# Gated cross-attention with a routed expert layer, eight cores: head keys 120 columns apart, the second norm in another PSUM bank, the gathers issued at other points

## The chip, the cores and the metric

The kernel runs on all eight cores of one Trainium2 chip, eight of the 64 batch entries on each, with no traffic between cores. A time is the device time of the slowest core in microseconds (us). In the profile PE is the tensor engine, PEld its weight loads, DVE the vector engine, ACT the scalar engine, POOL GpSimd and SP the queue that starts most transfers.

## The reference

```python
x = x + jnp.tanh(g_xattn[0]) * attention(ctx, _layernorm(x), ctx, mask, Wk, bk, Wq, bq, Wv, bv, Wo, bo)
x = x + jnp.tanh(g_ffn[0]) * experts(_layernorm(x), w_router, w_fc, w_gate, w_proj)
```

There are 256 tokens (T) and 120 context keys (S2) per entry, 256 channels, 16 heads of 16. The attention is `softmax(q k^T / 4)` over keys that are both allowed by the mask and not later than the token, times the values, times Wo. The expert layer takes a softmax over 16 router logits, sends each token to its two best experts (32 slots per expert and entry; later tokens are dropped), computes `silu(x Wg) * (x Wf)` times Wproj, and adds the two results weighted by their probabilities. All is fp32.

## The kernel before

The instruction order of each engine is written out by hand and engines wait on counted semaphores, so an instruction that waits holds all that stands behind it on its engine. The loop `step(b)` runs over the eight entries; in step b the engines do the maxima and scores of entry b, the end of the attention of entry b-1 (Wo, residual, second layer norm), and the keys, queries and values of entry b+1, whose normed input xn was made in the step before. Steps 4 to 7 also hold the routing of the first four entries. After the loop the expert layer runs in two groups of four entries (`dispatch`, `hidden`, `outputs`).

Products of q and k keep fp32 precision by splitting each operand into a high and a low part next to each other: a head's 16 channels become 64 rows, two heads make a block of 128 rows. `kbd` (128 rows, 16 heads, SP2 = 128 columns a head) holds each head's 120 keys in the rows of that head and zeros in the other's, so one product of 128 x 256 columns gives two heads. `maxima` fills a bank of PSUM with four heads in three products: a mask product of 512 columns (bf16, L1203), which adds a large negative number to forbidden keys, and two products of q and kbd of 256 columns each (fp32r, L1207); I call the three a unit, and there are eight in a step. The padding columns 120 to 127 hold zeros in kbd and -1 in `maskneg`. DVE takes the maximum of the 120 columns of each head (L738), ACT then takes exponentials of scores computed afresh with the maxima subtracted (L1232, L1233, 256 columns, keys on the 120 partitions).

PE's order in a step is: two units; `turn_inputs` (transposes of xn, L1136, into ps_in0); `heads_turned`; two units; `project_kv`; two units; `turn_heads` (L1264) and half of `project_q`; two units; `attend` (the output projection, L1271); `shifts`; the rest of `project_q`; `scores`; `turn_normed` (transposes of the second norm xn2, L1279); `turn_k` (transposes of the new keys, L1173); `values` of the first eight heads (L1248, into ps_out0); `turn_q` of the first 128 tokens (L1185, into ps_in0 and ps_in1); `values` of the other eight heads; `turn_q` of the other tokens. In step 4 the router's logits (L1288) stand before the first `values`.

`turn_normed(b)` runs in step b+1 and writes the bank `norm_bank(b)`: ps_out0, or ps_in0 for b = 6. ACT copies that bank out (`norm_turned`, L545) after its last exponential. As `values` writes ps_out0 too, it waits for this copy. ps_in0 is also written by `project_kv`; DVE reads the result there in `bias_k` and `bias_v`.

DVE's order in a step is: maxima 0, 1; `low_inputs`; maxima 2, 3; `heads_normed`; `bias_k`, `bias_v`; maxima 4 to 7; `split_k`; `residual` (L812), which waits for `attend`, and the moments; `bias_q`; `norm_again` (xn2); `split_q`; `moments_in`; `turn_k`; `norm_in` (xn for two entries on, L706), which PE's next `turn_inputs` waits for. In step 5 `choose_first` follows, in step 6 `choose_second`.

The results of the first five entries of the expert layer go to DRAM and come back by token through indirect transfers that POOL issues, four per entry (`gather(n)`, L404); `add_rows(n)` on DVE adds them. The last three entries are collected on PE with weight tables that POOL scales (`weigh(m)`, L391) and PE turns (`turn_weights(m)`, L1365). POOL's order at the end is: gather 0, weigh 0, gather 1, weigh 1, weigh 2, gather 2 (after `hidden` has done gf4), gather 3 (after gf7), gather 4 (after its rows are in DRAM). After the loop `kbd`'s memory is used again for collection tables, `kbd_rows`.

Of the kernel before, what the change touches and what calls it, by code (L numbers as in the profile page):

```python
# [22 lines left out]
F32 = mybir.dt.float32  # L23
F32R = mybir.dt.float32r
# [9 lines left out]
B, T, C, S2, H = ROWS // CORES, 256, 256, 120, 16  # L34
P = 128
# [6 lines left out]
GROUPS = B // GB  # L42
QK = 4 * HD
HP = P // QK
NBLK = H // HP
SP2 = 128
MH = 8
BIG = float(2 ** 30)
EPS = 1e-5
# [3 lines left out]
LAST = B - 1  # L53
GATHERED = 5
# [17 lines left out]
def build(nc, x, ctx_in, mask, g_x, g_f, Wk, bk, Wq, bq, Wv, bv, Wo, bo, w_r, w_fc, w_gate, w_proj,  # L72
          c_ident, c_upper, c_causal, c_iota, c_first, c_shift, out):
    st = ExitStack()
    with st:
        def sb(name, shape, dt=F32):
            return st.enter_context(nc.sbuf_tensor(name, shape, dt))
# [4 lines left out]
        def steps(name, names):  # L82
            return Steps(sem(name), names.split())
# [12 lines left out]
        bigident = sb("bigident", [P, P], BF16)  # L96
# [24 lines left out]
        qscale = sb("qscale", [P, 2, TT])  # L121
        maskneg = sb("maskneg", [P, 2, TT, SP2], BF16)
        shiftq = sb("shiftq", [P, 2, TT, H // MH, P], F32R)
# [7 lines left out]
        qf, y = rows_qy[:, 0], rows_qy[:, 1]  # L131
        qcat = sb("qcat", [P, TT, H, 4, HD], F32R)
        qT = sb("qT", [P, NBLK, T], F32R)
        kbd = sb("kbd", [P, H, SP2], F32R)
        work = sb("work", [P, H * T])
        pT = work[:, :].rearrange("p (h t) -> p h t", h=H)
        yu = sb("yu", [P, H // 4, T])
# [31 lines left out]
        flat_rows = lambda a, n: a[:, :, :].rearrange("p a b -> p (a b)") if n == 2 else a[:, :, :, :].rearrange("p a b c -> p (a b c)")  # L169
# [3 lines left out]
        disp = [by_expert(qcat_rows[:, j]) for j in range(2)]  # L173
        comb = [by_expert(xn2[:, 2 * m:2 * m + 2].rearrange("p b t c -> p (b t c)")) for m in range(COLLECTED - 1)]
        comb.append(by_expert(biases[:, :, :].rearrange("p j c -> p (j c)")))
        kbd_rows = flat_rows(kbd, 2)
        combT = ([qT[:, 0:QCH], qT[:, QCH:2 * QCH]],
                 [chunks(kbd_rows[:, half * SLOTS * TT:(half + 1) * SLOTS * TT]) for half in range(2)],
                [chunks(xh[:, 2 * half:2 * half + 2].rearrange("p b t c -> p (b t c)")) for half in range(2)])
# [8 lines left out]
        x2T = [half[:, s * CC * T:(s + 1) * CC * T].rearrange("p (c t) -> p c t", c=CC) for half in x2T_rows for s in range(2)]  # L188
# [4 lines left out]
        ps = {f: [st.enter_context(nc.psum_tensor(f"ps_{f}{j}", [P, 512], F32)) for j in range(2)]  # L193
              for f in ("in", "max", "score", "out")}
        score_banks = ps["score"] + ps["max"]
        rank_bank = (ps["in"][1], ps["score"][0])
        norm_bank = lambda b: ps["in"][0] if b == LAST - 1 else ps["out"][0]
        slot_banks = (ps["in"], ps["max"])
        hidden_banks = ps["score"] + ps["in"]
        collect_banks = ps["in"] + ps["score"][:1]  # L200
# [11 lines left out]
        gps_c = steps("gps_c", "ones scales zeros k_lo q_lo v_lo")  # L212
# [10 lines left out]
        dve_v = steps("dve_v", "v")  # L223
# [10 lines left out]
        act_d = steps("act_d", "yu0 yu1 yT x2T")  # L234
# [14 lines left out]
        pe_m = steps("pe_m", " ".join(f"ds{b}0 ds{b}1" for b in range(GB)) + " " + of_pairs("gf"))  # L249

        pe_o = steps("pe_o", "pj0 pj1")
# [77 lines left out]
        def _(gp):  # L329
# [57 lines left out]
            def weigh(m):  # L387

                gp.wait_ge(dve_x.sem, dve_x.upto("take", m))
                for t in range(TT):  # L390
                    ins = nc.gpsimd.tensor_tensor(comb[m][:, t], comb[m][:, t], pk[:, t, GB - COLLECTED + m, :].unsqueeze(2)  # L391
                                                  .broadcast_to([P, E, CAP]), ALU.mult)
                ins.then_inc(gps_m.sem, 1)

            def gather(n):

                g, b, rows = n // GB, n % GB, gathered[n % ROWS_KEPT]
                gp.wait_ge(dve_t.sem, dve_t.upto("idx", g))
                gp.wait_ge(staged_out[n % STAGED], 16 * (n // STAGED + 1))
                if n >= ROWS_KEPT:  # L400
                    gp.wait_ge(dve_g.sem, dve_g.upto("fin", n - ROWS_KEPT))
                for t in range(TT):
                    for k in range(K):
                        nc.gpsimd.indirect_dma_start(rows[:, k, t, :], None, in_dram[n][:, :], bass.IndirectOffsetOnAxis(  # L404
                            ap=idx[:, g, t, k, b:b + 1], axis=0)).then_inc(rows_in[n % ROWS_KEPT], 16)
# [23 lines left out]
            nc.gpsimd.memset(vext[:, :, :, HD + 1:2 * HD], 0.0)  # L429
            nc.gpsimd.memset(vext[:, :, :, HD:HD + 1], 1.0)  # L430
            nc.gpsimd.memset(wr[:, :, E:2 * E], 0.0)
            nc.gpsimd.memset(kbd[:, :, :].bitcast(F32), 0.0)
            nc.gpsimd.memset(maskneg[:, :, :, S2:SP2], -1.0).then_inc(gps_c.sem, 1)
            scale_in(0)
            gp.wait_ge(causal_in, 16 * len(CAUSAL))
            allowed(0)
# [19 lines left out]
            gp.wait_ge(pe_m.sem, pe_m.upto(f"ds{GB - 1}{CC - 1}", GROUPS - 1))  # L456
            gather(1)
            weigh(1)
            weigh(2)
            gp.wait_ge(pe_m.sem, pe_m.upto("gf4", GROUPS - 1))  # L460
            gather(2)
            gp.wait_ge(pe_m.sem, pe_m.upto("gf7", GROUPS - 1))
            gather(3)
            gather(GB)

        @block.scalar
# [223 lines left out]
        def _(dve):  # L690
# [41 lines left out]
            def maxima(b, units):  # L732

                s = b % 2
                for u in units:
                    t, quad = divmod(u, 4)
                    dve.wait_ge(pe_b.sem, pe_b.upto(f"max{u}", b))
                    V.tensor_reduce(shiftq[:, s, t, quad // 2, 4 * (quad % 2):4 * (quad % 2) + 4],  # L738
                                    ps["max"][u % 2][:, :].rearrange("p (h k) -> p h k", h=4)[:, :, 0:S2],
                                    AX, ALU.max).then_inc(dve_b.sem, 1)  # L740

            def low_inputs(b):
# [252 lines left out]
            def step(b):  # L995
                prev, cur, nxt, nxt2 = b >= 1, b < B, b + 1 < B, b + 2 < B
                if cur:
                    maxima(b, (0, 1))
# [5 lines left out]
                if cur:  # L1004
                    maxima(b, (2, 3))
# [109 lines left out]
        def _(pe):  # L1115
            mm, tr = nc.tensor.matmul, nc.tensor.transpose
# [60 lines left out]
            def turn_q(b, t):  # L1177
                pe.wait_ge(dve_a.sem, dve_a.upto(f"qlo{t}", b))
                if b:
                    pe.wait_ge(dve_v.sem, dve_v.upto("v", b))  # L1180
                for f in range(2):
                    if t:
                        pe.wait_ge(act_a.sem, act_a.upto(f"qT0{'ab'[f]}", b))
                    for g in range(4):
                        ins = tr(ps["in"][f][:, g * P:(g + 1) * P].bitcast(F32R),  # L1185
                                 flat(qcat[:, t])[:, (4 * f + g) * P:(4 * f + g + 1) * P], ident_r[:, :])
                    ins.then_inc(pe_a.sem, 1)

            def maxima(b, units):

                s = b % 2
                pe.wait_ge(gps_r.sem, gps_r.upto("maskneg", b))
                pe.wait_ge(dve_k.sem, dve_k.upto("kTb", b))
                for u in units:
                    t, quad = divmod(u, 4)
                    bank = ps["max"][u % 2]
                    if quad == 0:
                        pe.wait_ge(act_a.sem, act_a.upto(f"qT{t}b", b))
                    if u >= 2:
                        pe.wait_ge(dve_b.sem, dve_b.upto(f"max{u - 2}", b))  # L1200
                    elif b >= 1:
                        pe.wait_ge(act_s.sem, act_s.upto(f"e{6 + u}", b - 1))
                    mm(bank[:, :].rearrange("p (h k) -> p h k", h=4), bigident[:, :],  # L1203
                       maskneg[:, s, t, :].unsqueeze(1).broadcast_to([P, 4, SP2]), start=True, stop=False)
                    for p in range(2):
                        g = 2 * quad + p
                        ins = mm(bank[:, p * 2 * SP2:(p + 1) * 2 * SP2], qT[:, g, t * P:(t + 1) * P],  # L1207
                                 kbd[:, HP * g:HP * (g + 1), :].rearrange("p h k -> p (h k)"), start=False, stop=p == 1)
                    ins.then_inc(pe_b.sem, 1)
# [26 lines left out]
            def values(b, f):  # L1236

                for g in (2 * f, 2 * f + 1):
                    bank = ps["out"][f]
                    if g == 0 and 1 <= b < LAST:  # L1240
                        pe.wait_ge(act_d.sem, act_d.upto("x2T", b - 1))
                    if g == 2 and b >= 1:
                        pe.wait_ge(dve_d.sem, dve_d.upto("x1", b - 1))
                    if g == 2 and b == GB:
                        pe.wait_ge(dve_gl.sem, dve_gl.upto("glog", 0))
                    pe.wait_ge(act_s.sem, act_s.upto(f"e{2 * g + 1}", b))
                    for j in range(4):
                        ins = mm(bank[32 * j:32 * (j + 1), (g % 2) * T:(g % 2 + 1) * T], vext[:, b % 2, 4 * g + j, :],  # L1248
                                 pT[0:S2, 4 * g + j, :], start=True, stop=True)
                    if g % 2:  # L1250
                        ins.then_inc(pe_d.sem, 1)
# [22 lines left out]

            def turn_normed(b):
                pe.wait_ge(dve_d.sem, dve_d.upto("xn2", b))
                for c in range(CC):
                    for t in range(TT):
                        ins = tr(norm_bank(b)[:, c * T + t * P:c * T + (t + 1) * P], xn2[:, b % GB, t, c * P:(c + 1) * P],  # L1279
                                 ident[:, :])  # L1280
                ins.then_inc(pe_d.sem, 1)
# [117 lines left out]
            def step(b):  # L1399
# [34 lines left out]
                if nxt:  # L1434
                    turn_q(b + 1, 0)
# [107 lines left out]
```

## Time and profile before

| | before |
|---|---|
| median of 3 runs | 269.58 us (268.84 to 271.26) |
| profiled execution | 268.11 us |
| its span, slowest core (5) | 266.3 us |
| spans of the eight cores | 261.3 to 266.3 us |
| PE, DVE, ACT, POOL busy | 90%, 77%, 49%, 36% |

The span runs from the first to the last instruction of the slowest core; the execution's own time is 1.8 us longer. Times in the rows below count from the start of the span. Matmul ends are modelled, so the duration of one matmul contains its way through the array, and successive matmuls overlap; the distance between two starts is the better measure of their pace. The number in square brackets at the end of a timeline row is the idle time before it and what ended it. Steps of the loop start at 20.4, 40.9, 61.3, 81.0, 100.8, 121.5, 141.3 and 162.1 us.

### The profile page before, as it was taken

How to read it: one execution, taken by the hardware profiler on the slowest of the kernel's cores; microseconds unless marked ns; L12 is line 12 of the kernel's file. 1: busy time of each engine (PE TensorE's matmuls, PEld its weight loads, DVE VectorE, ACT ScalarE, POOL GpSimd, SP SyncE). 2: the span in 40 equal slices, each digit the busy share in tenths (PEclk: the TensorE clock that was granted, in tenths of full speed). 3: DMA queues.
4: the chain of work that ended last, by engine and by line, in shares of the span. 5: the costliest groups of instructions: out<-in, count | busy, mean ns of one | idle time of the engine just before them, and what ended most of it. 6: DMA issues, size and time to landing. Idle time of an engine off the chain costs nothing. (4 is left out here: it accounts for less than half of the span.)

```text
span 266.3 us, 5277 instructions; the slowest of 8 cores (261.3 to 266.3 us)
## 1 busy us (share of the span) xinstructions
PE 240.2 (90%) x2035; PEld 197.5 (74%) x2035; DVE 204.9 (77%) x471; ACT 131.0 (49%) x263; POOL 96.5 (36%) x144
## 2 busy tenths in 40 slices
PE   5957799989999999999998999899999898996892
PEld 1745688968978978978976877778888476983772
DVE  2198888879898899897899896755578894844955
ACT  2363194485495495485394294275244453233410
POOL 5455352145146145144145030000134078664320
PEclk9998999999999999999999999999999999999998
DMA  6750374712623713003000000000000374223645
GB/s 144 192 143 0 65 193 104 191 55 62 171 68 62 188 52 60 5 0 56 12 0 1 2 0 2 0 2 0 0 2 0 116 184 137 42 81 117 142 99 197
DMA packets 24823, 19.64 MB, mean 74 GB/s; under 512 B 4192, under 2 KB 24032, under 8 KB 24800
## 3 DMA queue, kind: packets, MB, share of 16 engines
q1 hardware_dynamic: 18896, 13.42, 18.6%
q10 hardware_dynamic: 4944, 3.28, 5.9%
q0 software_dynamic: 960, 2.62, 4.3%
q8 instruction: 16, 0.26, 0.4%
q14 instruction: 7, 0.06, 0.1%
HBM read 14.60 MB, written 4.72 MB: 73 GB/s over the span
## 5 line engine op out<-in xcount | busy, mean ns | idle before, releaser
L738 DVE TENSOR_REDUCE shiftq<-ps_max 128x4 fp32r<-128x480 f32 x64 | 39.0, 651 | 7.9 <-PE ps_max L1207 7.8
L1207 PE MATMUL ps_max<-kbd,qT 128*128 128x256 f32 x128 | 34.6, 381 | 0.0
L378 POOL TENSOR_TENSOR veps<-mv,epst 128x2 f32<-128x2 f32 x8 | 1.6, 195 | 75.4 <-DVE mv L701 75.4
L1203 PE MATMUL ps_max<-maskneg,bigident 128*128 128x512 bf16 x64 | 25.3, 395 | 2.0 <-DVE shiftq L738 2.0
L1207 PEld LDWEIGHTS ps_max<-kbd,qT 128*128 128x128 f32 x128 | 25.4, 199 | 2.1 <-issue 0.3
L518 ACT ACTIVATE work<-ps_score 120x512 f32<-120x512 f32 x32 | 17.5, 610 | 6.6 <-PE ps_score L1233 6.6
L1384 PE MATMUL ps_out<-wp,hid 128*32 128x256 f32 x256 | 15.8, 383 | 4.4 <-DVE th L947 2.4
L1248 PE MATMUL ps_out<-work,vext 120*32 120x256 f32 x256 | 16.9, 384 | 2.5 <-ACT staged L545 1.9
L1185 PEld LDWEIGHTS ps_in<-ident_r,qcat 128*128 128x128 f32 x128 | 11.7, 139 | 8.7 <-issue 4.5
L531 ACT CAST qT<-ps_in 128x512 fp32r<-128x512 f32 x32 | 17.3, 598 | 1.2 <-PE ps_in L1185 1.2
L518 ACT ACTIVATE work<-ps_max 120x512 f32<-120x512 f32 x32 | 17.7, 625 | 0.0
L1232 PE MATMUL ps_score<-qT,kbd 128*120 128x256 f32 x64 | 16.2, 288 | 0.6 <-ACT shiftT L513 0.6
L1232 PE MATMUL ps_max<-qT,kbd 128*120 128x256 f32 x64 | 16.5, 292 | 0.0
L1185 PE MATMUL ps_in<-ident_r,qcat 128*128 128x128 f32 x128 | 14.0, 252 | 2.7 <-DVE qcat L788 2.3
L1233 PE MATMUL ps_max<-shiftT,shift 128*120 128x256 f32 x64 | 15.8, 280 | 0.0
L1233 PE MATMUL ps_score<-shiftT,shift 128*120 128x256 f32 x64 | 15.7, 279 | 0.0
L1384 PEld LDWEIGHTS ps_out<-wp,hid 128*32 128x32 f32 x256 | 7.3, 109 | 11.0 <-DVE th L947 2.9
L1271 PE MATMUL ps_out<-back_rows,turn_rows 128*128 128x256 f32 x64 | 15.1, 379 | 0.0
L513 ACT CAST shiftT<-ps_max 128x256 fp32r<-128x256 f32 x16 | 5.2, 376 | 20.0 <-PE ps_max L1216 20.0
L499 ACT CAST kcat<-in_rows 120x512 fp32r<-120x512 f32 x8 | 5.0, 620 | 20.3 <-DVE in_rows L754 14.8
L788 DVE SCALAR_TENSOR_TENSOR qcat<-rows_qy,qscale,qcat 128x256 fp32r<-128x256 f32 x32 | 13.9, 491 | 0.1
L706 DVE TENSOR_SCALAR turn_rows<-xin,mv,rstd 128x256 f32<-128x256 f32 x16 | 11.6, 766 | 2.5 <-POOL rstd L359 1.2
(217 smaller groups left out, 669.6 us busy)
## 6 DMA issues: line engine op xcount, KB each, us to landing
wg<-in_L_ffn_w_gate SPq DMA_DIRECT2D x4, 512.0 KB, 4.2
wf<-in_L_ffn_w_fc SPq DMA_DIRECT2D x4, 512.0 KB, 6.2
wp<-in_L_ffn_w_proj SPq DMA_DIRECT2D x4, 512.0 KB, 7.6
xin<-in_x ACTq DMA_DIRECT2D x6, 256.0 KB, 2.8
out<-x SPq DMA_DIRECT2D x5, 256.0 KB
outputs<-staged SPq DMA_DIRECT2D x2, 512.0 KB, 4.6
out<-x ACTq DMA_DIRECT2D x3, 256.0 KB
in_rows<-in_ctx ACTq DMA_DIRECT2D x6, 120.0 KB, 3.5
```

The costliest lines, as they stand in the source:

```text
L518: nc.scalar.activation(pT[0:S2, 2 * u:2 * u + 2, :], score_banks[u % 4][0:S2, :] .rearrange("p (h t) -> p h t", h=2), ACT.Exp).then_inc(ac ...
L531: nc.scalar.copy(qT[:, 4 * f:4 * f + 4, t * P:(t + 1) * P], ps["in"][f][:, :].rearrange("p (g t) -> p g t", g=4)).then_inc(act_a.sem, 1)
L738: V.tensor_reduce(shiftq[:, s, t, quad // 2, 4 * (quad % 2):4 * (quad % 2) + 4], ps["max"][u % 2][:, :].rearrange("p (h k) -> p h k", h=4) ...
L788: ins = V.scalar_tensor_tensor(qcat[:, t, :, r, :], heads(qf[:, t, :]), qscale[:, b % 2, t:t + 1], qcat[:, t, :, 0, :], ALU.mult, ALU.subt ...
L1185: ins = tr(ps["in"][f][:, g * P:(g + 1) * P].bitcast(F32R), flat(qcat[:, t])[:, (4 * f + g) * P:(4 * f + g + 1) * P], ident_r[:, :])
L1203: mm(bank[:, :].rearrange("p (h k) -> p h k", h=4), bigident[:, :], maskneg[:, s, t, :].unsqueeze(1).broadcast_to([P, 4, SP2]), start=True ...
L1207: ins = mm(bank[:, p * 2 * SP2:(p + 1) * 2 * SP2], qT[:, g, t * P:(t + 1) * P], kbd[:, HP * g:HP * (g + 1), :].rearrange("p h k -> p (h k) ...
L1232: mm(dst, kbd[:, h, 0:S2], qT[:, u, :], start=True, stop=False)
L1233: ins = mm(dst, shift[:, h % MH, :], shiftT[:, h // MH, :], start=False, stop=True)
L1248: ins = mm(bank[32 * j:32 * (j + 1), (g % 2) * T:(g % 2 + 1) * T], vext[:, b % 2, 4 * g + j, :], pT[0:S2, 4 * g + j, :], start=True, stop= ...
L1271: ins = mm(ps["out"][1][:, t * C:(t + 1) * C], yT[:, c, t * P:(t + 1) * P], wo[:, c, :], start=c == 0, stop=c == CC - 1)
L1384: ins = mm(ps["out"][f][j * CAP:(j + 1) * CAP, (q % 2) * C:(q % 2 + 1) * C], hid[:, e, b * CAP:(b + 1) * CAP], wp[:, e, :], start=True, st ...
```

## The change

The heads' keys stand SP2 = 120 columns apart instead of 128. A mask product is then 480 columns wide and each product of q and kbd 240; the bank's last 32 columns stay unused. The padding of `maskneg` and its memset go. The tile of kbd keeps its size, since its memory is used again after the loop. DVE reads 480 adjacent columns instead of 120 out of each 128.

The second norm of every entry but the last is turned in ps_in0 instead of ps_out0. So `values` no longer waits for ACT's copy; `turn_q` of the first tokens, the next writer of ps_in0, does, and `turn_normed` waits until DVE has read the values there (`bias_v`).

On POOL, gather 2 is issued after gf3 instead of gf4 and ahead of weigh 2, and gather 4 waits also for the second half of outputs(6).

```diff
-SP2 = 128
+SP2 = 120
@@
-        kbd = sb("kbd", [P, H, SP2], F32R)
+        kbd_all = sb("kbd", [P, H * P], F32R)
+        kbd = kbd_all[:, 0:H * SP2].rearrange("p (h k) -> p h k", h=H)
@@
-        kbd_rows = flat_rows(kbd, 2)
+        kbd_rows = kbd_all[:, :]
@@
-        norm_bank = lambda b: ps["in"][0] if b == LAST - 1 else ps["out"][0]
+        norm_bank = lambda b: ps["in"][0] if b < LAST else ps["out"][0]
@@
-            nc.gpsimd.memset(kbd[:, :, :].bitcast(F32), 0.0)
-            nc.gpsimd.memset(maskneg[:, :, :, S2:SP2], -1.0).then_inc(gps_c.sem, 1)
+            nc.gpsimd.memset(kbd_all[:, :].bitcast(F32), 0.0).then_inc(gps_c.sem, 1)
@@
             weigh(1)
+            gp.wait_ge(pe_m.sem, pe_m.upto("gf3", GROUPS - 1))
+            gather(2)
             weigh(2)
-            gp.wait_ge(pe_m.sem, pe_m.upto("gf4", GROUPS - 1))
-            gather(2)
             gp.wait_ge(pe_m.sem, pe_m.upto("gf7", GROUPS - 1))
             gather(3)
+            gp.wait_ge(pe_o.sem, pe_o.upto("pj1", GATHERED + 1))
             gather(GB)
@@ def maxima, on DVE
-                                    ps["max"][u % 2][:, :].rearrange("p (h k) -> p h k", h=4)[:, :, 0:S2],
+                                    ps["max"][u % 2][:, 0:4 * SP2].rearrange("p (h k) -> p h k", h=4),
@@ def turn_q, on PE
                     if t:
                         pe.wait_ge(act_a.sem, act_a.upto(f"qT0{'ab'[f]}", b))
+                    elif f == 0 and b >= 2:
+                        pe.wait_ge(act_d.sem, act_d.upto("x2T", b - 2))
@@ def maxima, on PE
-                    mm(bank[:, :].rearrange("p (h k) -> p h k", h=4), bigident[:, :],
+                    mm(bank[:, 0:4 * SP2].rearrange("p (h k) -> p h k", h=4), bigident[:, :],
@@ def values, on PE
-                    if g == 0 and 1 <= b < LAST:
-                        pe.wait_ge(act_d.sem, act_d.upto("x2T", b - 1))
@@ def turn_normed, on PE
                 pe.wait_ge(dve_d.sem, dve_d.upto("xn2", b))
+                if b + 2 < B:
+                    pe.wait_ge(dve_v.sem, dve_v.upto("v", b + 2))
```

## Rows read from the trace of the kernel before

**Rows 1.** List of cores: span and mean granted clock as a share of 2.4 GHz.

```profile
core 5: 266.3 us, clock 0.991
...
die 0 (median of its cores): 262.6 us, clock 0.983
die 1 (median of its cores): 265.2 us, clock 0.992
```

**Rows 2.** Page, part 1: busy us, share of the span, instructions.

```profile
PE 240.2 (90%) x2035; PEld 197.5 (74%) x2035; DVE 204.9 (77%) x471; ACT 131.0 (49%) x263; POOL 96.5 (36%) x144
```

**Rows 3.** Table by stretch: length, busy PE, PEld, DVE, ACT, POOL, clock, DMA share, GB/s.

```profile
81.04:100.76 19.72, 19.11 (x165) 16.44 (x165) 18.00 (x42) 12.52 (x27) 7.93 (x14) 1.00 0.43 102
...
141.26:162.10 20.84, 19.53 (x165) 16.44 (x165) 18.68 (x45) 12.11 (x27) 4.18 (x7) 1.00 0.00 1
```

**Rows 4.** Timeline of PE, end of step 3 into step 4: start, length, instruction.

```profile
95.74 0.89 PE L1173 MATMUL ps_score<-ident_r,kcat 120*128 120x120 f32 x8
97.24 1.07 PE L1248 MATMUL ps_out<-work,vext 120*32 120x256 f32 x16 [0.61 <-ACT hid L545]
98.24 0.87 PE L1185 MATMUL ps_in<-ident_r,qcat 128*128 128x128 f32 x8
99.04 1.07 PE L1248 MATMUL ps_out<-work,vext 120*32 120x256 f32 x16
...
100.75 0.39 PE L1203 MATMUL ps_max<-maskneg,bigident 128*128 128x512 bf16 x1
...
101.22 0.39 PE L1203 MATMUL ps_max<-maskneg,bigident 128*128 128x512 bf16 x1
...
101.69 0.60 PE L1136 MATMUL ps_in<-ident,turn_rows 128*128 128x128 f32 x4
```

**Rows 5.** Timeline of ACT, end of step 3.

```profile
96.54 0.65 ACT L545 COPY hid<-ps_out 128x512 f32<-128x512 f32 x1
```

**Rows 6.** Timeline of DVE, steps 3 and 4.

```profile
90.51 0.75 DVE L812 SCALAR_TENSOR_TENSOR x<-ps_out,tg_x,xb 128x512 f32<-128x512 f32 x1 [0.37 <-PE ps_out L1271]
...
99.28 1.80 DVE L706 TENSOR_SCALAR turn_rows<-xin,mv,rstd 128x256 f32<-128x256 f32 x2
101.42 1.22 DVE L738 TENSOR_REDUCE shiftq<-ps_max 128x4 fp32r<-128x480 f32 x2 [0.34 <-PE ps_max L1207]
...
110.23 0.75 DVE L812 SCALAR_TENSOR_TENSOR x<-ps_out,tg_x,xb 128x512 f32<-128x512 f32 x1 [0.37 <-PE ps_out L1271]
```

**Rows 7.** Timeline of PE, step 4: products of 512, 256 and, in plain fp32, 256 columns.

```profile
103.92 1.54 PE L1153 MATMUL ps_in<-wkv,cT 128*120 128x512 f32 x6
...
108.30 1.89 PE L1271 MATMUL ps_out<-back_rows,turn_rows 128*128 128x256 f32 x8
...
111.38 0.28 PE L1232 MATMUL ps_score<-qT,kbd 128*120 128x256 f32 x1
111.50 0.28 PE L1233 MATMUL ps_score<-shiftT,shift 128*120 128x256 f32 x1
```

**Rows 8.** Timeline of PE, steps 6 and 7: waits for a maximum.

```profile
144.30 0.38 PE L1203 MATMUL ps_max<-maskneg,bigident 128*128 128x512 bf16 x1 [0.63 <-DVE shiftq L738]
...
165.88 0.38 PE L1203 MATMUL ps_max<-maskneg,bigident 128*128 128x512 bf16 x1 [0.38 <-DVE shiftq L738]
```

**Rows 9.** Timelines of POOL and PE, the last 40 us.

```profile
229.97 2.05 POOL L391 TENSOR_TENSOR biases<-biases,pk 128x512 f32<-128x512 f32 x2 [1.76 <-DVE biases L931]
232.42 1.15 POOL L404 DMA_INDIRECT xb<-outputs,idx  x1 [0.40 <-PE ps_score L1354]
...
250.08 0.94 POOL L404 DMA_INDIRECT in_rows<-outputs,idx  x1 [6.67 <-DMA outputs<-staged]
...
247.45 1.93 PE L1384 MATMUL ps_out<-wp,hid 128*32 128x256 f32 x32 [1.70 <-DVE kcat L963]
249.31 1.09 PE L1365 MATMUL ps_max<-ident,biases 128*128 128x128 f32 x8
```

## The prediction

> **What bounds the kernel now.** I read the list of cores first: the granted clock is 0.98 to 0.99 of 2.4 GHz on both dies and the slowest core, 5, takes 266.3 us, so clock is no issue [rows 1]. The busy shares come next: PE 90%, DVE 77% [rows 2]. The table by stretch then shows where: a step of the attention loop takes 19.72 us with PE busy 19.11 and DVE 18.00; step 6 takes 20.84 with DVE at 18.68 [rows 3]. Two engines are nearly full, so whatever PE gives up is worth only what DVE lets through.
>
> The timeline of PE from step 3 into step 4 shows the one real gap. Eight key transposes (L1173) start at 95.74; the next group, the value products (L1248), starts at 97.24 after 0.61 us of idle released by ACT's copy of the second norm (L545), which ends at 96.54 + 0.65 = 97.19 [rows 4, 5]. Eight equal transposes at 98.24 are followed by value products after 0.80 [rows 4]. So the gap costs 97.24 - 95.74 - 0.80 = 0.70 us. The same wait stands before the value products in steps 2, 3, 5 and 6; in step 4 the router logits stand there.
>
> **The two edits on the path.**
>
> *Narrower products.* A unit (mask product plus two maxima products) streams 512 + 2 x 256 = 1024 columns and comes every 101.22 - 100.75 = 0.47 us [rows 4]. It will stream 480 + 2 x 240 = 960. Price of a column: six 512-column products take 1.54 us, one 0.396 (0.39 in the short rows), so they are (1.54 - 0.39) / 5 = 0.230 apart; 256-column ones are 111.50 - 111.38 = 0.12 apart; (0.230 - 0.117) / 256 = 0.44 ns a column [rows 7]. 64 columns are 28 ns a unit. Should loading the second weights set the pace of the first product, its 7 ns are lost: 21 ns. I take 25 ns, 0.2 us a step of eight units, and 1.6 us over 64 units only if PE set the end everywhere.
>
> A rule that speaks against the gain: the Trainium skill, "TensorE: Matmul & The Clock Gate", section "LDWEIGHTS (loading the stationary operand)", puts a load at columns / 1.2 GHz, 107 ns for 128, longer than 240 columns stream (100 ns); by it a unit saves 20 ns and 64 save 1.3 us. The trace's fp32r transposes, which load 128 columns each, come (0.87 - 0.25) / 7 = 0.09 us apart, quicker than the rule [rows 4].
>
> DVE's maximum reads 480 values before and after (L738), 1.22 us for two, so nothing changes there [rows 6]. The memset of the padding goes; the 2048-column one of kbd stays and the setup waits for that. Copies into kbd write the same elements at another stride: nothing.
>
> *Second norm in ps_in0.* Transposes of xn2 no longer write ps_out0, so the value products need not await ACT's copy. The wait moves behind them, to turn_q(b+2, 0) of the same step, which queues 1.00 us of value products first (97.24 to 98.24) [rows 4]: PE would reach it at 96.54 + 1.00 = 97.54, after the copy's end at 97.19 [rows 5], margin 0.35. The other new wait, for bias_v before these transposes, is met: DVE does it before the step's fifth maximum, and the transposes come only after all eight and the scores. If the copy came over 0.35 late, turn_q and the next step's maxima behind it would slip by the excess; nothing here makes it late. So PE gains 0.70 us in steps 2, 3, 5 and 6. Step 4 gains nothing, its logits need the copied data itself, and step 7 already used ps_in0.
>
> **What DVE lets through.** In step 4 PE starts turning inputs (L1136) at 101.69; the xn it needs is done at 99.28 + 1.80 = 101.08 [rows 4, 6]. With 0.1 for the hand-over, turning may move up only 0.5 relative to DVE. From there PE runs without a gap to the output projection, and six units lie on the way (0.15 gain); its end releases DVE's residual (L812, 110.23, after 0.37 idle), and from the residual DVE runs almost without a gap to the next xn: 90.51 to 101.08 is 10.57 us [rows 6]. That loop is 0.1 + (110.23 - 101.69) - 0.15 + 10.57 = 19.06 us against 19.72: a step can gain 0.66 at most, where PE alone would gain 0.70 + 0.20 = 0.90.
>
> Gain at the turning of inputs, T, and at the residual, R, step by step. Steps 0 and 1 wait on DVE more than once; I give them 0.3: T2 = 0.3, R2 = 0.45. T3 = min(0.3 + 0.9, 0.45 + 0.5) = 0.95, R3 = 1.1. T4 = 1.6, R4 = 1.75. Step 4 keeps its stall: T5 = 1.8, R5 = 1.95. In step 6 PE already waits 0.63 us for a DVE maximum (144.30), since DVE does the first routing choice ahead of it, and in step 7 0.38 (165.88) [rows 8]. PE's 0.9 of step 5 and of step 6 only lengthen these waits; about 0.15 from units behind them is left. The loop ends 2.1 us earlier.
>
> **The gathers.** gather(2) moves up from 232.42 to about 230.4 and past weigh(2), which then ends near 237.3 (four issues of 1.2, then 2.05) instead of 232.0; the transposes that turn its table start at 249.31 [rows 9], twelve microseconds later. Its four DMAs still run beside hidden(1), where PE sets the pace. gather(4) gets a further wait, for outputs(6) on PE, done at 247.45 + 1.93 = 249.38, while it already waits for its DMA until 250.08 [rows 9]: cover 0.7 us. gather(4) is last on POOL. I take 0 for the tail. If the cover failed, gather(4) and add_rows(4) behind it would slip by as much; a re-ordered queue could give or take 0.3.
>
> **Sum.** Profiled execution: 268.11 us, span 266.3, so 1.8 around it. 266.3 - 2.1 = 264.2, plus 1.8 is 266.0. The median of the runs, 269.58, lies 1.5 above that execution; I keep the distance: 267.5 us.
>
> **Rivals.**
>
> *A: narrow fp32r products fall out of the one-pass form (slower).* The place is L1207. Every fp32r product that multiplies has 256 or 512 columns here; the narrower ones are all transposes, one record each, 0.09 us apart, so no fall-back is seen [rows 4]. But a transpose is no product, so these rows do not settle it. The Trainium skill, "TensorE: Matmul & The Clock Gate", section "Terms", says that the transpose mode of trn2 is 4 times faster for FP32, which no product here shows. A plain fp32 product of 256 columns takes two instructions 0.216 us apart ((1.89 - 0.38) / 7), 0.43 us in all against 0.12 [rows 7]. At 240 columns that is 0.40, 0.29 more, times 128 products: +37 us, 305 us. It decides as soon as a product costs over 0.016 us more than now (2.1 us over 128). Against it: nothing in these rows ties pace to width. Chance 0.12.
>
> *B: DVE does not hold PE back.* If the chain on DVE shortens when it starts earlier, PE keeps 4 x 0.70 + 1.6 = 4.4 us: 265.2 us. Against: DVE at 18.0 of 19.72 [rows 3]. Chance 0.20.
>
> *C: the stall only moves.* ACT or DVE are late at turn_q or at xn, and the steps keep 19.7 less some of the units' share: 0.6 us in all, 269.0 us. For: DVE's idle before its first maximum is only 0.34 [rows 6]. Chance 0.20.
>
> **The numbers.** Forecast 0.48, C 0.20, B 0.20, A 0.12. About 1% is what a measurement of this kernel tells from no change, 2.7 us: under 266.9 counts as faster. Faster: 0.19 from B, 0.13 from the forecast's own scatter: 0.32. Slower: A and 0.02 of C, 0.14. Within 1%: 0.54. The range 264.8 to 270.6 takes in B and C with the runs' scatter of about 1 us (268.84 to 271.26) and leaves out A.
>
> **What the profile after would show.** Units 0.44 us apart, not 0.47 (A: over 1 us). No idle from ACT's second-norm copy at L1248 except in step 4's logits. Steps 3 and 4 near 19.1 and 20.1 us (B: 18.8; C: 19.6), and a new or longer wait of L1136 on xn and, in step 6, over a microsecond of waiting for a maximum. The stretch from 182 us on unchanged in length. The forecast fails if a product's pace hangs on its width, or if DVE's 10.57 us chain changes length.

## The result and the profile after

| | before | after |
|---|---|---|
| median | 269.90 us (267.62 to 272.44, 21 runs) | 267.45 us (265.45 to 269.45, 21 runs) |
| ratio after / before | | 0.9911, 95% interval 0.9886 to 0.9936 |
| profiled execution | 268.11 us | 267.55 us |
| its span, slowest core | 266.3 us (core 5) | 265.7 us (core 3) |

The change makes the kernel 0.9% faster, some 2.4 us (0.6% to 1.1%). Ratios leave out the executions in which the cores of one die ran at a lower granted clock and took longer; the medians hold all. The two profiled spans differ by 0.53 us only. From the first mask product to `dispatch` the slowest core of after is 2.89 us quicker (154.63 against 157.52), but its first mask product comes 1.52 us later (21.91 against 20.39) and its tail behind the second `hidden` is 0.89 longer (44.20 against 43.31). Both ends differ by as much between the cores of one execution: in before the first mask product comes at 19.4 to 20.8 us, in the kernel with gather(2) moved alone, whose loop is that of before, at 19.8 to 23.9. So the loop is the place to look for the change; the tail is taken up at the end.

List of cores, after: span and mean granted clock.

```profile
core 3: 265.7 us, clock 0.981
...
die 0 (median of its cores): 265.2 us, clock 0.983
die 1 (median of its cores): 261.1 us, clock 0.987
```

The page of after, part 1, beside [rows 2]:

```profile
PE 241.9 (91%) x2035; PEld 198.8 (75%) x2035; DVE 206.8 (78%) x471; ACT 130.8 (49%) x263; POOL 97.3 (37%) x143
```

The instruction counts say what was done: POOL has one less (the memset of the padding), all others the same number. The clock is as before, so the time came out of the order of the work and its widths.

Timeline of PE in after, end of step 3 into step 4, beside [rows 4]. Line numbers after the edit are up to three higher.

```profile
95.37 0.60 PE L1282 MATMUL ps_in<-ident,xn 128*128 128x128 f32 x4
95.73 0.87 PE L1174 MATMUL ps_score<-ident_r,kcat 120*128 120x120 f32 x8
96.53 1.07 PE L1249 MATMUL ps_out<-work,vext 120*32 120x256 f32 x16
97.53 0.88 PE L1188 MATMUL ps_in<-ident_r,qcat 128*128 128x128 f32 x8
98.34 1.07 PE L1249 MATMUL ps_out<-work,vext 120*32 120x256 f32 x16
99.38 0.93 PE L1188 MATMUL ps_in<-ident_r,qcat 128*128 128x128 f32 x8
100.16 0.38 PE L1206 MATMUL ps_max<-maskneg,bigident 128*128 128x480 bf16 x1
...
100.59 0.38 PE L1206 MATMUL ps_max<-maskneg,bigident 128*128 128x480 bf16 x1
...
101.22 0.63 PE L1137 MATMUL ps_in<-ident,turn_rows 128*128 128x128 f32 x4
```

The value products start 96.53 - 95.73 = 0.80 us after the key transposes, with no idle in front of them; before it was 97.24 - 95.74 = 1.50 [rows 4]. The second norm's transposes (L1282) now write ps_in. The query transposes at 97.53, which now carry the wait for ACT's copy, start 1.00 after the values and show no idle either. The first two units stand 100.59 - 100.16 = 0.43 apart. Behind the second there is a small new gap: it is done at about 100.59 + 0.44 = 101.03, and the inputs (L1137) start at 101.22, 0.19 later. Before, L1136 followed the second unit by 101.69 - 101.22 = 0.47, one unit [rows 4]: no gap.

ACT and DVE of after, at the same place and at the next residual, beside [rows 5, 6]:

```profile
96.53 0.65 ACT L546 COPY hid<-ps_in 128x512 f32<-128x512 f32 x1
```

```profile
90.49 0.75 DVE L813 SCALAR_TENSOR_TENSOR x<-ps_out,tg_x,xb 128x512 f32<-128x512 f32 x1 [0.35 <-PE ps_out L1272]
...
99.27 1.81 DVE L707 TENSOR_SCALAR turn_rows<-xin,mv,rstd 128x256 f32<-128x256 f32 x2
101.11 1.22 DVE L739 TENSOR_REDUCE shiftq<-ps_max 128x4 fp32r<-128x480 f32 x2
...
109.64 0.75 DVE L813 SCALAR_TENSOR_TENSOR x<-ps_out,tg_x,xb 128x512 f32<-128x512 f32 x1 [0.35 <-PE ps_out L1272]
```

The copy ends at 96.53 + 0.65 = 97.18, 0.35 before turn_q reaches it at 97.53. On DVE, xn is done at 99.27 + 1.81 = 101.08 and the first maximum follows at 101.11 with no idle in its brackets; before there were 0.34 us [rows 6]. The chain from residual to xn is 101.08 - 90.49 = 10.59 us (10.57 before), and residual to residual is 109.64 - 90.49 = 19.15 against 19.72. So DVE's chain now seems to set the length of this step; the lighter DVE below tests it.

Table by stretch of after, steps 3, 4 and 6, columns as in [rows 3]; then the waits of PE for a maximum in steps 6 and 7, beside [rows 8].

```profile
80.98:100.16 19.18, 19.14 (x165) 16.47 (x165) 18.03 (x42) 12.41 (x27) 7.93 (x14) 1.00 0.43 105
100.16:120.96 20.80, 20.16 (x183) 17.13 (x183) 18.66 (x44) 13.02 (x28) 9.56 (x17) 1.00 0.12 21
139.91:160.71 20.80, 19.61 (x165) 16.54 (x164) 19.02 (x45) 12.02 (x27) 4.83 (x8) 1.00 0.00 1
```

```profile
143.57 0.36 PE L1206 MATMUL ps_max<-maskneg,bigident 128*128 128x480 bf16 x1 [1.08 <-DVE shiftq L739]
...
164.51 0.36 PE L1206 MATMUL ps_max<-maskneg,bigident 128*128 128x480 bf16 x1 [0.40 <-DVE shiftq L739]
```

Step 3 lost 0.54 us. Step 6 lost almost nothing: its wait for a maximum grew from 0.63 to 1.08.

To see the loop without the tail I took, on each of the eight cores of a profiled execution, the distance between the first mask products of successive steps, and of these the median. The last column is the sum of steps 1 to 7 against before (step 7 to the first product of `dispatch`; the rows are rounded, the sums are not). Step 0 is left out: between before and a kernel whose loop is the same (only the gathers differ) it moved by 0.17, as inputs are still landing there.

```
                      step 0     1      2      3      4      5      6      7   1 to 7
before                 20.39  20.41  19.73  19.73  20.80  19.72  20.86  15.81
after                  20.11  20.15  18.93  19.16  20.81  18.96  20.78  15.85   -2.42
products alone         19.94  20.27  19.54  19.56  20.59  19.56  20.78  15.79   -0.96
bank alone             19.98  20.29  19.15  19.29  20.94  19.13  20.85  15.87   -1.54
gathers alone          20.22  20.41  19.72  19.72  20.79  19.71  20.84  15.81   -0.05
products and bank      20.10  20.16  18.93  19.16  20.82  18.96  20.77  15.85   -2.42
after, DVE lighter     21.03  20.16  18.93  18.94  20.59  18.96  20.22  15.85   -3.41
before, DVE lighter    19.81  20.40  19.73  19.72  20.79  19.71  20.00  15.81   -0.89
after, heads single    20.58  21.66  20.48  20.45  22.12  20.45  21.54  16.45    +6.1
```

The stretches behind the loop kept their length in every kernel: `dispatch` to the first `hidden` 10.61 before and 10.60 after, first to second `hidden` 34.47 and 34.44. So the loop's 2.4 us are the gain.

### The profile page after: what moved, and what is told of

It reads as the page before. It is cut to its first block and busy times, and to the rows that moved or that the text cites. A ratio compares the mean times of both kernels' runs of the same rounds, so it can differ in the third digit from the quotient of the medians.

```text
span 265.7 us, 5276 instructions; the slowest of 8 cores (258.6 to 265.7 us)
## 1 busy us (share of the span) xinstructions
PE 241.9 (91%) x2035; PEld 198.8 (75%) x2035; DVE 206.8 (78%) x471; ACT 130.8 (49%) x263; POOL 97.3 (37%) x143
## 5 line engine op out<-in xcount | busy, mean ns | idle before, releaser
L1210 PE MATMUL ps_max<-kbd,qT 128*128 128x240 f32 x128 | 33.1, 368 | 0.0
L1206 PE MATMUL ps_max<-maskneg,bigident 128*128 128x480 bf16 x64 | 24.4, 382 | 2.5 <-DVE shiftq L739 2.5
L1387 PE MATMUL ps_out<-wp,hid 128*32 128x256 f32 x256 | 18.6, 414 | 3.9 <-DVE kcat L964 2.0
L1188 PEld LDWEIGHTS ps_in<-ident_r,qcat 128*128 128x128 f32 x128 | 12.7, 145 | 9.7 <-DVE qcat L789 6.3
L1188 PE MATMUL ps_in<-ident_r,qcat 128*128 128x128 f32 x128 | 15.0, 263 | 3.5 <-DVE qcat L789 3.3
L1387 PEld LDWEIGHTS ps_out<-wp,hid 128*32 128x32 f32 x256 | 8.3, 115 | 12.0 <-ACT xnT L601 2.5
```

Of the source, the lines that this page charges most:

```text
L1188: ins = tr(ps["in"][f][:, g * P:(g + 1) * P].bitcast(F32R), flat(qcat[:, t])[:, (4 * f + g) * P:(4 * f + g + 1) * P], ident_r[:, :])
L1206: mm(bank[:, 0:4 * SP2].rearrange("p (h k) -> p h k", h=4), bigident[:, :], maskneg[:, s, t, :].unsqueeze(1).broadcast_to([P, 4, SP2]), st ...
L1387: ins = mm(ps["out"][f][j * CAP:(j + 1) * CAP, (q % 2) * C:(q % 2 + 1) * C], hid[:, e, b * CAP:(b + 1) * CAP], wp[:, e, :], start=True, st ...
```

## Experiments: the change taken apart

**Products alone.** Keys 120 columns apart, bank and gathers as before. The lines on kbd's tile, on the memset and on DVE's reading, which belong to this edit too, are left out here.

```diff
-SP2 = 128
+SP2 = 120
@@ def maxima, on PE
-mm(bank[:, :].rearrange("p (h k) -> p h k", h=4), bigident
+mm(bank[:, 0:4 * SP2].rearrange("p (h k) -> p h k", h=4), bigident
```

> The kernel before with the keys 120 columns apart alone. My account: units come 0.439 us apart instead of 0.464, as in the changed kernel; steps 2 and 3 lose at most their eight units, 19.73 to about 19.53, and the stall of 0.61 us before the first value products stays. Over the loop 0.9 to 1.4 us less, total 0.4% faster. Rival (ACT's copy, not PE, sets the step): steps 2 and 3 keep 19.73 and the total does not move. Rival (narrow products cost more than the mask saves): units no closer than 0.464.

Measured: ratio 0.9973 (0.9926 to 1.0021), steps 1 to 7 shorter by 0.96 us. Units are 439 ns apart at the median, where before has 464: 25 ns. Steps 1 to 5 gain 0.14, 0.19, 0.17, 0.21 and 0.16, the predicted 0.2 a step; steps 6 and 7 gain 0.08 and 0.02. No product falls out of the one-pass form, so rival A is refuted. The interval of the ratio holds 1; the gain rests on the steps.

**Bank alone.** The second norm in ps_in0 and the moved waits.

```diff
-norm_bank = lambda b: ps["in"][0] if b == LAST - 1 else ps["out"][0]
+norm_bank = lambda b: ps["in"][0] if b < LAST else ps["out"][0]
@@ turn_q
+elif f == 0 and b >= 2:
+    pe.wait_ge(act_d.sem, act_d.upto("x2T", b - 2))
@@ values
-if g == 0 and 1 <= b < LAST:
-    pe.wait_ge(act_d.sem, act_d.upto("x2T", b - 1))
@@ turn_normed
+if b + 2 < B:
+    pe.wait_ge(dve_v.sem, dve_v.upto("v", b + 2))
```

> The kernel before with the second norm in ps_in0 alone. My account: the 0.61 us of idle before the value products is gone in steps 2, 3, 5 and 6; steps 2, 3 and 5 fall by 0.4 to 0.7 us, no more than the DVE loop allows (turning of the inputs follows xn at 0.15 us, not 0.63); step 4 stays at 20.8. Over the loop 1.7 to 2.2 us less, 0.7% faster. Rival (the stall only moves to the query transposes): those wait for ACT and the steps keep 19.7.

Measured: ratio 0.9932 (0.9895 to 0.9969), steps 1 to 7 shorter by 1.54. Steps 2, 3 and 5 gain 0.58, 0.44 and 0.59 of the 0.70 that the stall was worth, step 4 gives back 0.14, step 6 gains 0.01. The waits of PE over the loop show where the missing part went. Before (engine and line, what it waited for: us in total, times, longest):

```profile
PE ps_max L1203 <- DVE shiftq L738: 2.0, 4, 0.6
PE ps_out L1248 <- ACT staged L545: 1.9, 3, 0.6
...
PE ps_out L1248 <- ACT hid L545: 0.6, 1, 0.6
```

Bank alone, the same view and stretch:

```profile
PE ps_max L1205 <- DVE shiftq L738: 2.5, 4, 1.1
```

The four waits of the values for ACT's copy (1.9 + 0.6) are gone, and the one for a maximum in step 6 is 1.1 instead of 0.6. The bank gives more than the narrow products, yet less than four times 0.70 = 2.8.

**Products and bank**, with the gathers as before; its diff is those two.

> The changed kernel with the gathers where they were before. My account: the loop as in the changed kernel (2.7 us less than before) and the total 0.9% faster, the same as with the gathers moved. Rival (the gathers give or take part of the change): total off 0.991 by 0.003 or more.

Measured: ratio 0.9932 (0.9894 to 0.9970), 267.3 us median against 269.77. Every step within 0.01 us of after, and 2.42 us off steps 1 to 7, as the whole change. The parts alone add up to 0.96 + 1.54 = 2.50: they add to within 0.1 us. So these two edits are all of the gain in the loop.

**Gathers alone.**

```diff
+gp.wait_ge(pe_m.sem, pe_m.upto("gf3", GROUPS - 1))
+gather(2)
 weigh(2)
-gp.wait_ge(pe_m.sem, pe_m.upto("gf4", GROUPS - 1))
-gather(2)
@@
+gp.wait_ge(pe_o.sem, pe_o.upto("pj1", GATHERED + 1))
 gather(GB)
```

> The kernel before with the two moved gathers alone. My account: loop equal to 0.02 us, tail (from the first product of the second expert group) equal within the scatter from core to core, total within 0.3%. Rival (the gathers' issue beside DVE and the transfers beside the stores cost time): the tail's shortest core falls from 38.9 us by 0.3 us or more, or rises by as much.

Measured: ratio 0.9969 (0.9942 to 0.9996), with the loop as before. The interval just leaves out 1, which is more than the predicted nothing, so I took the edit apart once more: gather(2) moved alone (the first four changed lines) and the wait of gather(4) alone (the fifth).

> The kernel before with one edit of the gathers alone: gather(2) is issued after gf3 instead of gf4 and ahead of weigh(2); gather(4) as before. The two gather edits together measured a ratio of 0.9969 [0.9942, 0.9996], against the prediction's nothing, while the loop of steps 1 to 7 stayed within 0.05 us of before. Theory 1 (they are worth nothing and 0.9969 is scatter, since single tails differ by 3 us between dies): 0.998 to 1.002, and the stretches from 182 us on within 0.3 us of before on the die with the shorter spans. Theory 2 (the earlier gather takes its transfers out of the way of the last stretch, worth 0.8 us): ratio about 0.997, with the gain in the stretch behind the second hidden product. Rival (weigh(2) 5 us later delays the transposes of its table): above 1.000, with PE idle before L1365.

> The kernel before with the other edit of the gathers alone: gather(4) waits also for the second half of outputs(6); gather(2) as before. Theory 1 (the wait is covered, since gather(4) is held by its own rows until 250.08 us and outputs(6) is done at 249.38): 0.998 to 1.002. Theory 2 (gather(4)'s transfers kept out of the last outputs are where the 0.3% of both edits comes from): ratio about 0.997, last stretch 0.8 us shorter. Rival (the cover fails where a tail is long, and gather(4) with add_rows(4) slips): over 1.001, by up to 0.7 us.

Measured: 0.9994 (0.9955 to 1.0034) and 1.0012 (0.9971 to 1.0054). Neither half shows a gain or a loss clear of noise. The first interval still holds 0.997 and the second ends just above it, so a gain of 0.3% from gather(2) is not excluded. The shortest tails (second `hidden` to the end, the quickest core) are 38.9 us before, 38.5 with both edits, 38.5 and 38.9 with one. But bank alone, whose gathers are those of before, has 38.5 too, and after and products and bank, which differ by the gathers alone, both have 38.7; so these 0.4 us do not come from the gathers. So the gathers are worth between nothing and 0.3%, and the predicted nothing stands as the likelier. Timeline of POOL in after, beside [rows 9]:

```profile
229.21 0.98 POOL L405 DMA_INDIRECT xb<-outputs,idx  x1 [1.81 <-PE ps_in L1357]
...
234.02 2.06 POOL L392 TENSOR_TENSOR biases<-biases,pk 128x512 f32<-128x512 f32 x2
237.23 0.99 POOL L405 DMA_INDIRECT turn_rows<-outputs,idx  x1 [1.15 <-PE ps_in L1357]
...
249.63 0.94 POOL L405 DMA_INDIRECT in_rows<-outputs,idx  x1 [7.76 <-PE ps_out L1387]
```

gather(2) comes first and weigh(2) ends at 236.08, where the transposes of its table start at 249.28. gather(4) is now released by PE, at 249.63; so it is on seven of the eight cores of after, while in before its rows released it on all eight.

## Experiments: does DVE hold the loop?

The theory says that from step 3 on DVE's chain sets the step. `split_q` writes the low half of q twice, two instructions of 506 ns for each row tile; I left out one of the two (the product of the two low halves), and filled its rows with zeros once, for which DVE's first `split_q` has to wait. This takes 2 of 4 instructions, about 0.8 us (an estimate, as the four take 1.66 us in a row in after), off DVE in every step and nothing off PE. I did it on after and on before.

```diff
+for t in range(TT):
+    nc.gpsimd.memset(qcat[:, t, :, 3, :].bitcast(F32), 0.0)
@@ split_q
-for r in (1, 3):
+for r in (1,):
@@ before the loop, on DVE
+dve.wait_ge(gps_c.sem, gps_c.upto("zeros"))
 split_q(0)
-dve.wait_ge(gps_c.sem, gps_c.upto("zeros"))
```

> The changed kernel with 0.83 us less work for DVE in each step: of the query's two copies of its low part only the first is made, the other, which meets the keys' low part, stays zero (the product of the two low parts is left out). My account (DVE's loop caps the gain): without the cap PE alone sets the steps, so step 3 falls from 19.16 to about 18.85, steps 2 and 5 by at most 0.1, the wait of 1.08 us for a maximum in step 6 shrinks and step 6 falls from 20.8 to about 20.0; turning of the inputs no longer follows xn at 0.15 us. In all 1.2 to 1.8 us under the changed kernel, ratio 0.985. Rival (PE and ACT set the steps already): steps 2, 3 and 5 unchanged, ratio 0.991.

> The same lighter DVE (the product of the two low parts left out) in the kernel before. My account: there PE with its stall sets the steps, so steps 2, 3, 4 and 5 stay at 19.73, 19.73, 20.80 and 19.72 and only the step-6 wait of 0.63 us and those of step 7 shrink: 0.7 to 1.2 us, ratio 0.997. Rival (DVE set the steps before too): steps 2, 3 and 5 fall by 0.3 us or more each.

Measured on after: ratio to before 0.9837 (0.9788 to 0.9886), 265.15 us median against 270.06; steps 1 to 7 another 0.99 us shorter than in after. On before: 0.9936 (0.9899 to 0.9973), 0.89 us. The steps tell more than the sums. On before the lighter DVE pays in step 6 alone (20.86 to 20.00), and steps 1 to 5 do not move by more than 0.01: there PE set the pace. On after it pays in step 6 (0.56) and also in steps 3 and 4 (0.22 each). So the change turned steps 3 and 4 from steps that PE holds into steps that DVE holds, and steps 2 and 5 keep PE as their bound. After with the lighter DVE, table by stretch of step 3 and DVE's first maximum behind xn:

```profile
80.84:99.77 18.93, 18.93 (x164) 16.46 (x164) 16.88 (x40) 12.40 (x27) 7.96 (x14) 1.00 0.39 106
```

```profile
98.10 1.81 DVE L709 TENSOR_SCALAR turn_rows<-xin,mv,rstd 128x256 f32<-128x256 f32 x2
100.41 1.22 DVE L741 TENSOR_REDUCE shiftq<-ps_max 128x4 fp32r<-128x480 f32 x2 [0.49 <-PE ps_max L1212]
```

PE is busy for the whole 18.93, and DVE again waits 0.49 before its maximum. On before, step 6 with the lighter DVE no longer shows the wait of [rows 8]. The third mask product of that step:

```profile
145.36 0.38 PE L1205 MATMUL ps_max<-maskneg,bigident 128*128 128x512 bf16 x1
```

This version beats both kernels, at the price of a product that it leaves out.

## Experiment: how narrow may a product be?

In after, each product of two heads is cut into two of one head, 120 columns: the same columns, twice the products and weight loads.

```diff
-ins = mm(bank[:, p * 2 * SP2:(p + 1) * 2 * SP2], qT[...],
-         kbd[:, HP * g:HP * (g + 1), :].rearrange("p h k -> p (h k)"), ..., stop=p == 1)
+for j in range(HP):
+    ins = mm(bank[:, (p * 2 + j) * SP2:(p * 2 + j + 1) * SP2], qT[...],
+             kbd[:, HP * g + j, :], ..., stop=p == 1 and j == 1)
```

> The changed kernel with each fp32r product of 240 columns cut into two of 120, the same weights loaded twice as often. Account 1 (pace follows columns, whatever the width): 120 columns apart by 50 to 60 ns and the unit stays near 0.44. Account 2 (loading 128 columns of weights sets a floor): products 0.09 to 0.12 us apart, unit 0.60 to 0.66, total 5 to 10 us longer. Account 3 (narrow fp32r products fall to the pace of plain fp32, four passes): 0.2 us apart, unit 1.0, total over 25 us longer.

Measured: ratio 1.0263 (1.0179 to 1.0347), 276.69 us, steps 1 to 7 longer than before by 6.1 us. Groups by line and form (busy us, mean ns of one | idle before); first after, then the cut products:

```profile
L1210 PE MATMUL ps_max<-kbd,qT 128*128 128x240 f32 x128 | 33.1, 368 | 0.0
```

```profile
L1211 PE MATMUL ps_max<-kbd,qT 128*128 128x120 f32 x256 | 43.8, 309 | 0.0
```

and two units in a row of the cut kernel:

```profile
85.85 0.38 PE L1206 MATMUL ps_max<-maskneg,bigident 128*128 128x480 bf16 x1
85.89 0.73 PE L1211 MATMUL ps_max<-kbd,qT 128*128 128x120 f32 x4
86.45 0.38 PE L1206 MATMUL ps_max<-maskneg,bigident 128*128 128x480 bf16 x1
```

A unit takes 607 ns at the median instead of 439 (the one shown 600). By the median of starts, successive products of 120 columns are 111 to 115 ns apart, though 120 columns at 0.44 ns are 53 ns. A product of 240 columns takes 115 ns to the next start and one of 256 takes 122. So at 120 columns the pace of these products stands at about 0.11 us and no longer follows the width; 240 columns stand just above that floor. The form of the product stays the same: the plain fp32 pace of 0.43 us [rows 7] is never seen. What sets the floor is not shown. It may be the loading of 128 weight columns, which each product needs; a fixed least distance between such products would give the same rows, as halving the width doubled loads and products alike. The Trainium skill, "TensorE: Matmul & The Clock Gate", section "LDWEIGHTS (loading the stationary operand)", puts such a load at 107 ns. The products, at 111 to 115, are 4 to 8 ns above that; the fp32r transposes, which load 128 columns each as well, come 0.09 us apart [rows 4], below it, so the load alone does not explain both. By the same rule a unit was to save 20 ns, as the prediction works out; it saved 25.

## Why the prediction was right, and where not

The forecast was 267.5 us and the median came out at 267.45. That they agree to 0.05 us is luck. The forecast took 2.1 us off a median of 269.58; measured in the same batch, before has 269.90 and the change is worth 2.45, so the two errors, 0.32 and 0.37, cancel. The loop itself gained 2.7 us where 2.1 were forecast. So the steps have to be judged one by one.

**Units: right.** Predicted 25 ns a unit, between 21 and 28; measured 25 (464 to 439). The bound of 21 stood for the case that the weight load swallows the 7 ns of the first product. It does not: the first product's start to the second's went from 306 to 285 ns, 21 = 14 for the mask's 32 columns and 7 for the product's 16. Behind the second product 4 show (464 - 39 - 306 = 119 to 439 - 39 - 285 = 115, where 39 is from the mask's start to the first product's), not 7.

**The stall: right.** The value products follow the key transposes by 0.80, the wait has gone to turn_q and costs nothing there, with the margin of 0.35 as worked out. The wait for `bias_v` does not show. Step 4 keeps its stall:

```profile
116.38 0.41 PE L1291 MATMUL ps_out<-staged,wr 128*32 128x256 f32 x2 [0.61 <-ACT hid L546]
```

**DVE's cap: right for steps 3 and 4, with its size a little off.** The loop through DVE was worked out at 19.06 us; residual to residual is 19.15. The rule that turning of inputs can gain 0.5 more than the residual before it holds too: by the median of the cores the residual had gained 0.76 in step 2 and 1.32 in step 3, so at most 1.26 and 1.82 at the next turning, and measured are 1.22 and 1.78. The margin of 0.5 that turning of inputs had against xn is used up: xn's end to L1137 is 101.22 - 101.08 = 0.14, the hand-over for which 0.1 was taken. That PE runs faster when this chain is shortened is what the lighter DVE shows, 0.22 us in each of steps 3 and 4. The sign of a wait here was to be "a new or longer wait of L1136 on xn"; it is there, but at 0.19 us so small that one finds it by subtraction only.

**Steps 0 and 1: mis-sized.** I gave them 0.3 together, from no row but the impression that they wait on DVE more than once. They gained 0.28 and 0.26, 0.54 in all; of step 0's part some 0.17 may be scatter. T2 was 0.60 where the forecast has 0.3, R2 0.76 where it has 0.45. Step 1 has its eight units (products alone: 0.14) and 0.12 from the bank.

**Step 4: the sign named for it was wrong.** The text says that step 4 would be near 20.1 us. By its own gains (T4 1.6, T5 1.8) it should have been 0.2 shorter than its 20.8, so 20.6; 20.1 was a slip. From the start of `turn_inputs` in step 4 to that in step 5 the gain was 0.15, near those 0.2; from mask to mask, the measure of the table, it was nothing (20.81), since the first units of step 4 had run ahead of DVE and then waited for xn.

**Step 5's gain is swallowed in step 6: right.** The wait for a maximum grew from 0.63 to 1.08, "over a microsecond" as named, and the bank alone does the same.

**Step 6's gain is swallowed in step 7: wrong.** This is the step that failed: "PE's 0.9 of step 5 and of step 6 only lengthen these waits; about 0.15 from units behind them is left". In step 7 the wait is 0.40 (0.38 before), not longer. From the residual of step 6 to that of step 7 the gain on the path grew from 2.16 to 2.74 us, 0.58 kept. The bank alone keeps 0.53 there (1.41 to 1.94), the products alone 0.06 (1.41 to 1.47), so it is the freed stall that is kept. DVE does not hold this stretch: the lighter DVE adds nothing to it, neither on after (2.25 to 2.83, again 0.58) nor on before (1.44 to 1.44). That fits the code, in which DVE makes no xn in step 6 for a later step. The wait in step 7 moved forward together with all before it. In the table, mask to mask, step 6 shows only 0.08 of gain, since its first part lost 0.45 to the longer wait (step 5's gain) and its end won the freed stall back.

**The sum.** Predicted for the loop 2.1 us; measured 2.42 in steps 1 to 7 and 2.70 with step 0. The excess of 0.3 that T2 had shrank to 0.11 by the residual of step 5 (2.06 against R5 = 1.95), since in steps 3 to 5 the stretch from turning to residual gave 0.10 to 0.12 and not 0.15, and the one from residual to the next turning 0.46 and not 0.5 where DVE capped it. The other 0.5 of the excess of 0.6 is step 6's.

**Gathers and memset: nothing, as predicted**, within what can be told. One cover was told wrongly: gather(4) was to be released by its own rows, 0.7 us after outputs(6), and on seven of eight cores PE released it. No loss shows: the shortest tail is 38.7 with this wait and without it (after; products and bank).

**Rivals.** A is refuted by the products alone. B gave PE 4.4 us with no cap of DVE; the steps gave 2.7, and the lighter DVE brings back another 0.99, all of it in steps 3, 4 and 6, where the forecast had DVE in the way. C gave 0.6; the stall did not move, and the bank alone gains 1.54. The experiments speak for the mechanism of the forecast up to the residual of step 6, and against it behind that.

## What to carry to other kernels

When two engines share a loop almost evenly, price an edit to one of them by the loop that runs through the other: take residual to residual by way of both, and the smaller saving is what the step gives. Do this for each step that has different work, as step 6 here, where the other engine has no input of a later step to make, and 0.58 of the stall's 0.70 was kept. Before narrowing a product, look for the least distance between two of them: from 256 to 240 columns a unit saved 25 of 28 ns, and cutting 240 into two of 120 saved nothing and cost 168 ns a unit. And compare a profiled span with another only after taking it apart: here its two ends hid 2.4 us of the loop's 2.9.

## What the runs showed of the hardware that was not expected

The tail behind the second `hidden` takes two lengths: in every profiled execution the cores of one die need 38.5 to 39.8 us and those of the other 40.7 to 45.2. Before it was die 1 (41.6 to 43.3 against 38.9 to 39.8), in after and in the two last experiments die 0 (after 41.8 to 44.2 against 38.7). So it belongs to no kernel. But within a batch of executions it stays with one die: by the medians of their cores' spans, die 0 took longer in all 21 executions of after and in all 47 of the batch with the two last experiments, and die 1 in 78 of 79 of the batch with the first four and in 35 of 37 of the batch between. The table by stretch of after, core 3 (long tail) and then core 7 (short):

```profile
240.00:245.00 5.00, 3.15 (x38) 1.40 (x36) 1.31 (x3) 2.52 (x5) 1.60 (x2) 1.00 0.65 189
245.00:250.00 5.00, 4.28 (x39) 2.50 (x40) 3.53 (x7) 1.31 (x4) 0.37 (x1) 0.66 0.31 99
```

```profile
240.00:245.00 5.00, 4.34 (x64) 2.86 (x55) 4.62 (x9) 3.23 (x6) 1.27 (x2) 1.00 0.63 190
245.00:250.00 5.00, 5.00 (x59) 3.94 (x58) 3.84 (x9) 1.34 (x3) 2.89 (x3) 1.00 0.70 183
```

Waits and PE's timeline of core 3 there:

```profile
ACT staged L601 <- remote: 2.4, 1, 2.4
```

```profile
245.72 3.62 PE L1387 MATMUL ps_out<-wp,hid 128*32 128x256 f32 x32 [2.00 <-DVE kcat L964]
```

ACT is released late, 2.4 us by what the view calls remote, no engine of its own core; PE then is busy 3.15 of 5 us, and in the next stretch its granted clock is 0.66, a mean over time at 2.4 and at 1.2 GHz. The 32 products take 3.62 us where [rows 9] show 1.93 for such a group. The clock does not make the tail long: on cores 0 and 1 of this execution, with tails of 41.8 and 42.6 us, it is 1.00 in the same stretch. What delays ACT on one die stays open; nothing here tested it. The long tail costs 2 to 5 us, as much as the change or more.
